# A language-model tower block on one core: first norm one step further ahead, bias as a matmul, work moved off ScalarE

## What was changed

- The embedding's norm and the first norm run for tile i + 3 in step i, not i + 2; the pipeline begins at step -3 (23 steps). Its output h lies in six buffers, not two, and PE still transposes xn of tile i + 2 in step i.
- The projection's bias is no longer added to h on POOL (hb); it is one more f16 matmul in the projection's sum, of rows prepared once on VectorE before the steps. The residual reads h.
- The factor of the scores is multiplied into the queries; the scaling of the negated maxima on VectorE goes, and the four maxima come one after another.
- Evacuating the keys goes from ScalarE (after the second group of exponentials) to VectorE (after the statistics of the first norm).
- Halves of expert weights: those of the common experts in the steps -1, 2, 5, 8, 11, 14, 16, 17; those of the unique experts among the expert tiles 8 and 11 to 17. They have a staging tile of their own, w1_f.

```diff
-            for i in range(-2, NT + 4):
+            for i in range(-3, NT + 4):
...
+        at_step = {i: n for n, i in enumerate((-1, 2, 5, 8, 11, 14, 16, 17))}
+        at_tile = {i: 2 * E + n for n, i in enumerate((8, 11, 12, 13, 14, 15, 16, 17))}
...
@@ gpsimd
-                j = i + 2
+                j = i + 3
                 if within(j, NT):
                     rstd_of(0, j + 1)
                     rstd_of(1, j + 1)
                     upto(pool, s_T, j - 1)
-                    centred(xn[:, par, :], h[:, par, :], 1, j + 1, s_xn)
+                    centred(xn[:, j % 2, :], h[:, j % HB, :], 1, j + 1, s_xn)
...
-                    upto(pool, s_h2, j - 3)
-                    pool.tensor_tensor(wide(hb[:, ds(j % 4, 1), :]), h[:, par, :], bproj_sb[:, :],
-                                       ALU.add).then_inc(s_hb, 1)
@@ scalar
-                        act_e.wait_ge(s_nmax, 2 * i + r // 2 + 1)
+                        act_e.wait_ge(s_max, RG * i + r + 1)
...
-                                                   bias=negmax[:, r, c:c + 1], scale=SCORE)
+                                                   bias=negmax[:, r, c:c + 1], scale=1.0)
...
-                if has_piece(i):
...
+                if i in at_step:
+                    piece_hi(at_step[i])
                 exps(0)
                 exps(1)
-                if within(i + 1, NT):
-                    act_e.wait_ge(s_K, i + 2)
-                    upto(act_e, s_S[RG - 1], i)
-                    act_e.activation(k_sb[:, 1 - par, :], bank[:, T_BANK, 0:QC], ACT.Copy,
-                                     scale=UN).then_inc(s_k, 1)
                 exps(2)
...
+                if t in at_tile:
+                    piece_hi(at_tile[t])
@@ vector
-                j, k = i + 2, i + 1
+                j, k = i + 3, i + 1
...
-                        dve.tensor_reduce(rawmax[:, r, :], bank[:, r, 0:QC].rearrange("p (c k) -> p c k", c=CH),
+                        upto(dve, s_P[r], i)
+                        dve.tensor_reduce(negmax[:, r, :], bank[:, r, 0:QC].rearrange("p (c k) -> p c k", c=CH),
                                           AX, ALU.max, negate=True).then_inc(s_max, 1)
...
-                maxima(0)
-                maxima(1)
+                for r in range(RG):
+                    maxima(r)
...
-                scaled(0, 2)
...
-                maxima(2)
-                maxima(3)
...
-                scaled(2, RG)
                 if within(j, NT):
-                    bn_stats(1, h[:, par, :], s_h, j + 1)
+                    bn_stats(1, h[:, j % HB, :], s_h, j + 1)
                 if within(j, NT):
                     bn_aggr(1, j + 1, s_xn, 2 * j)
+                if within(k, NT):
+                    dve.wait_ge(s_K, k + 1)
+                    upto(dve, s_S[RG - 1], i)
+                    dve.tensor_scalar(k_sb[:, 1 - par, :], bank[:, T_BANK, 0:QC], UN, None, ALU.mult).then_inc(s_k, 1)
...
-                        in1=wide(hb[:, ds((i - 2) % 4, 1), :]), op0=ALU.mult, op1=ALU.add).then_inc(s_h2, 1)
+                        in1=h[:, (i - 2) % HB, :], op0=ALU.mult, op1=ALU.add).then_inc(s_h2, 1)
...
@@ tensor
-                        ins = five(bank[:, V_BANK, D:2 * D],
-                                   ((a0h, hi), (a0h, lo), (a0l, hi), (a1h, mix), (a1l, mix)))
+                        to = bank[:, V_BANK, D:2 * D]
+                        pe.matmul(to, row_xs[:, :], bias_rows[:, :], start=True, stop=False)
+                        for lhs, rhs in ((a0h, hi), (a0h, lo), (a0l, hi), (a1h, mix)):
+                            pe.matmul(to, lhs, rhs, start=False, stop=False)
+                        ins = pe.matmul(to, a1l, mix, start=False, stop=True)
```

More of the change, by code:

```diff
@@ L39 @@
 CAP = N // E
+HB = 6
 TC = NT + E - 1
@@ L112, in build @@
         w_tmp = sb("w_tmp", [P, AC], F16)
-        stage = sb("stage", [P, 2, WE], F32)
+        stage = sb("stage", [P, 4096], F32)
+        w1_f = sb("w1_f", [P, 2, 2 * F], F32)
         e_w = sb("e_w", [P, 2 * E, W1], F16)
@@ L121, in build @@
         hg = sb("hg", [P, D], F32)
-        h = sb("h", [P, 2, D], F32)
-        hb = sb("hb", [P, 4, D], F32)
+        h = sb("h", [P, HB, D], F32)
+        row_xs = sb("row_xs", [P, P], F16)
+        bias_f = sb("bias_f", [P, 2, D], F32)
+        bias_h = sb("bias_h", [P, 2, D], F16)
+        bias_m = sb("bias_m", [P, 2, D], F32)
+        bias_rows = sb("bias_rows", [P, D], F16)
         stats = sb("stats", [P, 3, 6], F32)
@@ L137, in build @@
         o_t = sb("o_t", [P, QC], F32)
-        rawmax = sb("rawmax", [P, RG, CH], F32)
         negmax = sb("negmax", [P, RG, CH], F32)
@@ L195, in build @@
         scv = sb("scv", [P, NT], F32)
-        st = stage[:, :, :].rearrange("p a n -> p (a n)")
+        st = stage
         oh_s = st[:, 0:N // 2].bitcast(F16).rearrange("p (t s) -> p t s", t=NT)
@@ L235, in build @@
         s_mneg = [sem(f"s_mneg{n}") for n in range(3)]
-        s_hg, s_h, s_hb, s_xn = sem("s_hg"), sem("s_h"), sem("s_hb"), sem("s_xn")
+        s_hg, s_h, s_bias, s_xn = sem("s_hg"), sem("s_h"), sem("s_bias"), sem("s_xn")
         s_T, s_Thi, s_Tlo = sem("s_T"), sem("s_Thi"), sem("s_Tlo")
@@ L241, in build @@
         s_S = [sem(f"s_S{r}") for r in range(RG)]
-        s_max, s_nmax = sem("s_max"), sem("s_nmax")
+        s_max = sem("s_max")
         s_P = [sem(f"s_P{r}") for r in range(RG)]
@@ L267, in steps @@
         def steps(engine, body):
-            for i in range(-2, NT + 4):
+            for i in range(-3, NT + 4):
                 body(i, i % 2)
-        def has_piece(i):
-            return within(i, 4 * E)
+        at_step = {i: n for n, i in enumerate((-1, 2, 5, 8, 11, 14, 16, 17))}
+        at_tile = {i: 2 * E + n for n, i in enumerate((8, 11, 12, 13, 14, 15, 16, 17))}
         def lookup(engine, found, first, n):
@@ L303, in _, with load_first, load_second @@
             sp.dma_start(b1_sb[:, :, :], b1).then_inc(s_biases, 16)
-            def load_expert(x):
-                if x == 1:
-                    sp.wait_ge(s_wsplit, 2)
+            def load_first(x):
                 upto(sp, s_esplit, 2 * (x - 1))
-                sp.dma_start(stage[:, 1 - x % 2, 0:2 * F], wexp[:, x * WE:x * WE + 2 * F]).then_inc(s_exp[x % 2], 16)
+                sp.dma_start(w1_f[:, x % 2, :], wexp[:, x * WE:x * WE + 2 * F]).then_inc(s_exp[x % 2], 16)
+            def load_second(x):
                 sp.dma_start(e_2[:, x, :], wexp[:, x * WE + 2 * F:(x + 1) * WE]).then_inc(s_exp2, 16)
             sp.wait_ge(s_word, 16 * 2)
-            load_expert(0)
+            load_first(0)
+            load_first(1)
             def body(i, par):
-                if has_piece(i + 1) and par == 1 and i > 0:
-                    load_expert((i + 1) // 2)
+                if at_step.get(i - 1, 0) in (1, 3):
+                    load_first(at_step[i - 1] // 2 + 2)
+                if within(i - 1, 4 * E) and par == 1:
+                    load_second((i - 1) // 2)
                 if within(i - 2, NT):
@@ L330, in _ @@
             sp.dma_start(wide(b2_sb[:, :, :]), b2.broadcast_to([P, 2 * E * D])).then_inc(s_b2, 16)
+            for x in range(E, 2 * E):
+                load_first(x)
         @block.gpsimd
@@ L401, in body @@
                         pool.wait_ge(s_word, 16 * (j + 2))
-                        embed(j + 2, par)
-                    upto(pool, s_h2, j - 3)
-                    pool.tensor_tensor(wide(hb[:, ds(j % 4, 1), :]), h[:, par, :], bproj_sb[:, :],
-                                       ALU.add).then_inc(s_hb, 1)
+                        embed(j + 2, j % 2)
                 if within(i - 2, NT):
@@ L470, in _, with piece_hi @@
             act_e.wait_ge(s_dconst, 1)
+            def piece_hi(n):
+                x = n // 2
+                act_e.wait_ge(s_exp[x % 2], 16 * (x // 2 + 1))
+                if n % 2 == 0:
+                    act_e.activation(e_w[:, x, 0:F], w1_f[:, x % 2, 0:F], ACT.Copy, scale=XS).then_inc(s_ehi, 1)
+                else:
+                    upto(act_e, s_esplit, n - 1)
+                    act_e.activation(masked[:, :], w1_f[:, x % 2, F:2 * F], ACT.Copy,
+                                     scale=low_rows[:, :]).then_inc(s_ehi, 1)
             def body(i, par):
@@ L578, in _ @@
             dve.wait_ge(s_v, 1)
-            dve.tensor_scalar(low_heads[:, :], low_heads_i[:, :], UN / HD, None, ALU.mult).then_inc(s_dconst, 1)
+            dve.tensor_scalar(low_heads[:, :], low_heads_i[:, :], UN * SCORE / HD, None, ALU.mult).then_inc(s_dconst, 1)
             dve.wait_ge(s_whi, 1)
@@ L596, in bn_aggr, with piece_lo @@
                 dve.bn_aggr(out=mv[:, n, :], in_=stats[:, n, :]).then_inc(s_mv[n], 1)
+            def piece_lo(n):
+                x = n // 2
+                dve.wait_ge(s_ehi, n + 1)
+                high = masked[:, :] if n % 2 else e_w[:, x, 0:F]
+                stt(out=e_w[:, x, F + n % 2 * F:2 * F + n % 2 * F], in0=w1_f[:, x % 2, n % 2 * F:(n % 2 + 1) * F],
```

(51 more changed lines are left out.)

## What the kernel has to compute

```python
h = layer_norm(word_emb[ids] + pos_emb + type_emb[types]) * gamma + beta
n = norm(h)                                   # first norm of the block
q, k, v = split(n @ w_qkv.T)
p = softmax(q @ k.T * HEAD_DIM ** -0.5)
h = h + (p @ v) @ w_proj.T + b_proj
x = norm(h)                                   # second norm
# each token goes to one common expert; tokens over its capacity also to a unique one
h = h + common(x) + dropped * unique(x)       # expert: gelu(x @ W1 + b1) @ W2 + b2
```

## Where the time went without the edit

| | |
|---|---|
| median of 3 runs | 392.55 us (386.99, 392.55, 393.7) |
| profiled execution: time, span | 388.86 us, 387.1 us |
| busy share of the span | PE 76%, DVE 54%, ACT 52%, POOL 58% |
| 100 to 140 us, busy us of 40 | PE 31.47, DVE 25.57, ACT 28.87, POOL 31.38 |
| 260 to 300 us, busy us of 40 | PE 37.35, DVE 25.10, ACT 18.36, POOL 24.21 |

### Its profile

The page is one execution under the profiler, slowest core; times in us unless marked ns, Lnnn a source line. Parts: engine busy times, 40 slices in busy tenths (PEclk is TensorE's granted clock), DMA queues, the critical chain, the costliest instruction groups (busy, mean ns, idle before and its releaser), DMA issues.

```text
span 387.1 us, 10040 instructions
## 1 busy us (share of the span) xinstructions
PE 293.8 (76%) x3502; PEld 264.3 (68%) x3502; DVE 209.7 (54%) x616; ACT 200.2 (52%) x600; POOL 225.3 (58%) x343
## 2 busy tenths in 40 slices
PE   0058779887777789777864049999799989999970
PEld 0047567775666667666643039999699889999970
DVE  0527566664676674665553846777944344343420
ACT  1117766775778775777862015444445445454520
POOL 4677657787677776854124062655756756766341
PEclk9999988998999998999995558999989999999995
DMA  6270013315051523323003021333223322442000
GB/s 183 35 286 13 12 22 102 101 36 166 24 178 36 152 63 76 119 81 120 27 31 123 1 63 34 53 53 64 36 47 64 49 43 50 57 61 45 0 3 0
DMA packets 17665, 26.21 MB, mean 68 GB/s; under 512 B 4400, under 2 KB 14096, under 8 KB 17616
## 3 DMA queue, kind: packets, MB, share of 16 engines
q0 software_dynamic: 8832, 8.28, 13.5%
q1 hardware_dynamic: 8784, 17.29, 13.2%
HBM read 19.65 MB, written 7.01 MB: 69 GB/s over the span
## 4 chain that ended last, share of the span: by engine, by line
PE 49%; POOL 21%; DVE 12%; issue 10%; DMA 3%; ACT 2%; DVEq 0%; SPq 0%; POOLq 0%; ACTq 0%
PE bank L907 17%; PE bank L1125 17%; PE bank L982 5%; POOL rstd L377 4%; POOL xn L384 4%; POOL we L365 4%; PE bank L901 3%; PE bank L927 2%; POOL vare L373 2%; PE bank L902 2%; DVE rawmax L604 2%; POOL we L363 2%; DVE stats L590 1%; POOL mneg L375 1%; ACT probs L478 1%
## 5 line engine op out<-in xcount | busy, mean ns | idle before, releaser
L445 POOL DMA_INDIRECT out<-y,idx_out x34 | 55.3, 1627 | 53.5 <-DVE y L862 50.9
L1125 PE MATMUL bank<-e,stage 128*128 x408 | 73.8, 331 | 0.7 <-DVE yb L858 0.7
L562 ACT ACTIVATE stage<-bank,b_sb 128x128 f32<-128x128 f32 x204 | 57.0, 365 | 32.9 <-PE bank L907 32.8
L1125 PEld LDWEIGHTS bank<-e,stage 128*128 128x128 f32 x408 | 65.5, 190 | 1.0 <-issue 1.0
L478 ACT ACTIVATE probs<-bank,negmax 128x128 f32<-128x128 f32 x192 | 56.0, 395 | 16.9 <-DVE negmax L612 16.7
L907 PE MATMUL bank<-xg_hi,w 128*128 128x128 f16 x612 | 63.8, 225 | 0.0
L907 PE MATMUL bank<-xg_lo,w 128*128 128x128 f16 x408 | 61.6, 225 | 0.0
L907 PEld LDWEIGHTS bank<-xg_hi,w 128*128 128x128 f16 x612 | 54.0, 101 | 0.4
L433 POOL DMA_INDIRECT xg<-xrows,idx_in x34 | 35.7, 1051 | 26.6 <-DVE idx_in L800 16.6
L901 PE MATMUL bank<-ident,xn 128*128 128x128 f32 x32 | 11.0, 345 | 47.8 <-POOL xn L384 47.8
L604 DVE TENSOR_REDUCE rawmax<-bank 128x3 f32<-128x384 f32 x64 | 32.5, 549 | 24.1 <-PE bank L927 24.1
(11 more groups left out here) (181 smaller groups left out, 719.0 us busy)
## 6 DMA issues: line engine op xcount, KB each, us to landing
stage<-in_wexp SPq DMA_DIRECT2D x8, 768.0 KB, 4.6
e<-in_wexp SPq DMA_DIRECT2D x8, 576.0 KB
xrows<-xn SPq DMA_DIRECT2D x16, 128.0 KB, 1.7
out<-h SPq DMA_DIRECT2D x16, 96.0 KB
stage<-in_wqkvp SPq DMA_DIRECT2D x2, 576.0 KB, 5.5
b_sb<-in_b SPq DMA_DIRECT2D x1, 768.0 KB, 4.6
xg<-xrows,idx_in POOLq DMA_INDIRECT x34, 2.8
out<-y,idx_out POOLq DMA_INDIRECT x34, 3.5
```

The costliest lines, as they stand in the source:

```text
L445: pool.indirect_dma_start(out=out, out_offset=bass.IndirectOffsetOnAxis(ap=idx_out[:, o:o + 1], axis=0), in_=y[:, o % YB, :], in_offset=No ...
L562: ins = act_e.activation(act[:, par, f * P:(f + 1) * P], bank[:, 2 * par + half, (f % 3) * P:(f % 3 + 1) * P], ACT.Gelu, bias=b1_sb[:, ds( ...
L1125: ins = pe.matmul(to, act[:, 1 - par, c * P:(c + 1) * P], wide(e_2[:, ds(found[o], 1), c * D:(c + 1) * D]), start=(c == 0), stop=(c == FC ...
```

## Forecast, written ahead of the run

GpSimd's loop was taken to set the pace, 10.69 us a step. The terms -10.5 - 3.5 + 5 + 1.5 = -7.5 us gave 385 us, with 377 to 392 for 8 in 10.

## Measured

The edit saved 3.5% of the run time.

The changed kernel takes 374.87 us (median of 4 runs, 374.04 to 378.13); the kernel before, run beside it, 390.38 us (4 runs, 386.99 to 393.7). The medians differ by 15.5 us. The ratio, with the run of 393.7 us left out as a slow one, is 0.965 with a 95% interval of 0.953 to 0.976. The forecast was 385 us, and its range of 377 to 392 us does not contain the result.

The account below looks back on a forecast made before the run.

Parts of the forecast that it names:

- GpSimd's loop: Pipeline over tiles: chain from h to next h through GpSimd, 10.69 us a step, shortened by 0.75 us over 14 steps, -10.5 us.
- the loop of TensorE, VectorE and ScalarE: Scores to scores, 9.45 us without a first norm; gets shorter, showing only in the last three softmax steps, -3.5 us.
- The fill: Pipeline start: one more norm, 7.97 us, before the first scores, some 3 us of it overlapped; +5 us.
- strongest way to slower: Keys' evacuation behind h ties GpSimd's loop to TensorE's; step stays 10.69 us, about 400 us; slower by over 2%: 0.06.
- Last steps: Last three steps with softmax: keys off ScalarE and earlier first exponentials save 3.5 us, an estimate.
- late halves: Halves of weights in steps 16 and 17 add about 1.5 us; those among the expert tiles fall into idle time.

Follow-up runs that it names:

- ScalarE's part of the change alone: Against the kernel before: score factor in the queries, keys on VectorE, halves of weights moved; first norm for tile i + 2 and bias on GpSimd kept; 382.23 us, ratio 0.983.

## Looking back

### Why the prediction was wrong

**The main cause of the measured outcome is two parts of about equal weight.** One is hb, the adding of the projection's bias, taken from GpSimd's loop: with the bias back on GpSimd alone the kernel takes 381.23 us instead of 374.87, 6.4 us more. The other is the score factor in the queries, with which the scaling of the maxima on VectorE goes and the four maxima come one after another: with that undone alone it takes 380.12 us, 5.3 us more. The scaling and the order of the maxima were only undone together, so what each of the two is worth alone is not shown. Running the first norm a tile further ahead, the distance, is worth about 2 us (376.89 us without it, near the spread of the runs), and moving keys and halves of weights nothing (372.96 us with both put back). The parts don't add up to 15.5 us exactly: what one part is worth depends on the others. With keys and halves as before the change, score factor and order of the maxima make the difference between 381.93 and 372.96 us. Of the 10 us between the 385 us forecast and 374.87, 2.2 us lie in the kernel before, which took 392.55 us when the forecast was made and 390.38 us beside the changed kernel.

**The step that failed: the scaling was priced as a short link of GpSimd's loop, and the first twelve steps were forecast from that loop alone.** The forecast gave hb and the scaling together 0.75 us a step for 14 steps, -10.5 us; less hb's 0.63 us that leaves 0.12 us a step or 1.7 us for the scaling, which with the order of the maxima was worth 5.3 us. It also said that the loop of TensorE, VectorE and ScalarE would show only in the last three steps. Measured, the first twelve steps between scores gained 15.6 us, 6.5 of them in the first three; there, with the norm a tile ahead, the steps of tile 1 and 2 take 8.18 us each, shorter than GpSimd's loop (9.7 us in the quiet middle steps), and with the scaling put back 9.44 and 9.45 us. As a link of GpSimd's loop the scaling cost nothing: the statistics begin 0.46 us after h before the change, with the scaling between them, and 0.45 us after h without it. In the two kernels with ScalarE's other parts as before, norm ahead and bias as a matmul, h follows h after 10.05 us with the scaling and 10.08 us without it. What cost was its place. VectorE takes its instructions in order; the second scaling, 0.16 us of work, stood behind h, which waits for GpSimd, and the first scaling and the second pair of maxima behind the reciprocals, which wait for TensorE. So exponentials whose maxima were there waited too: 1.14 us in the step of tile 0 with the scaling put back, and at the end the exponentials began 2.56 us after the scores instead of 1.56. The forecast did have this in words ("gets its first exponentials earlier"), but counted it in three steps.

**hb was sized rightly, for the reason given.** Off the chain it was forecast at 0.63 us a step; put back alone it lengthened the nine middle steps by 0.74 us each. Running a tile further ahead did not hide it, as argued: GpSimd still stops for h and its statistics on VectorE in each step. Steps at full clock show the loop's parts. From h to h they take 10.69 us before the change; 10.33 us with hb but no split of weights in the step (the kernel with ScalarE's part of the change alone); 10.05 to 10.08 us with a split but no hb; and 9.69 to 9.70 us in the changed kernel's steps without either. So hb is 0.63 us of the 10.69 and a split 0.36 us.

**The middle steps gave more than the loop, and the rest is mostly slack.** Between scores they fell by 1.01 us a step, 98.76 to 89.66 us in all. Before, two of them held a stretch in which TensorE was granted half clock (the lower of its two levels, 1.2 and not 2.4 GHz), and the step around it was longer. This is the view by windows, each from one h to the next, before the change (window and its length in us, busy us of PE, PEld, DVE, ACT and POOL with counts, granted clock, DMA share, GB/s):

```profile
86.66:99.01 12.35, 9.79 (x113) 7.74 (x112) 6.94 (x22) 7.56 (x23) 8.25 (x16) 0.86 0.48 148
99.01:109.69 10.68, 8.72 (x119) 7.37 (x117) 7.01 (x24) 7.98 (x25) 8.23 (x16) 1.00 0.12 23
```

after it (neither of the two steps has a split of weights):

```profile
95.72:105.63 9.91, 8.27 (x100) 6.63 (x101) 6.49 (x20) 5.07 (x17) 7.46 (x15) 0.83 0.16 35
105.63:115.33 9.70, 9.62 (x127) 8.21 (x126) 6.57 (x21) 7.84 (x23) 7.25 (x15) 1.00 0.37 97
```

and in the changed kernel without the tile of distance (both steps with a split):

```profile
111.04:121.60 10.56, 8.37 (x116) 7.25 (x115) 7.24 (x22) 6.71 (x22) 8.09 (x15) 1.00 0.14 33
141.08:153.16 12.08, 9.88 (x116) 8.09 (x115) 7.24 (x22) 6.79 (x21) 8.09 (x15) 0.86 0.31 83
```

A step at a mean clock of 0.86 is 1.67 us longer before and 1.52 us longer without the distance, and with it, at 0.83, 0.21 us. In the other kernels such steps are 0.9 to 1.0 us longer without the distance (three, with ScalarE's part of the change alone), 0 to 0.05 us with it and the bias back on GpSimd (three), but 1.2 us with it and the scaling put back (one). That is what the distance buys in the middle: GpSimd is mostly not held up when TensorE is slow. Each kernel was profiled once, and the profiles hold none to three such stretches in the middle steps, so differences of a microsecond or two between two profiles can come from there. The forecast took the 10.69 us of the quiet steps for all of them.

**The fill was sized rightly, but only in part for the reason given.** It was forecast at +5 us, one more norm less an overlap, and measured +5.18. The first scores came at 28.87 us before the change, at 28.90 with the keys moved but the norm not ahead, at 30.31 with the norm ahead but keys (and halves) back on ScalarE, and at 34.05 with both. So neither costs over 1.5 us alone; together the keys stand, on VectorE, behind the h of a further tile. The forecast's strongest way to slower, in which keys behind h tie GpSimd's loop to TensorE's and the step stays at 10.69 us, had seen that place; it costs at the start, and the step did not stay at 10.69 us. Nor do earlier first scores pay by themselves: with keys and halves put back they come 3.7 us earlier, and the first three steps take 3.1 us longer.

**Last steps and late halves** came to -4.4 and +1.1 us where -3.5 and +1.5 were forecast. The 1.3 us that the expert tiles gained stay open: in the profiles of the other kernels they take 157.7 to 159.2 us, and no one part goes with it. Keys and halves were not tried apart.

### What to carry to other kernels

A short instruction can cost far more than its duration when it stands in its engine's queue behind one that waits for another engine, and a third engine waits for it. Look for such small links, and take them out or move them ahead of the wait: two scalings, 0.3 us of work a step, with the order of the maxima around them, were worth 5 us here. Work on an engine whose loop sets the step cost its full time here though that engine ran a tile further ahead (0.63 us forecast, 0.74 us a step measured); the distance paid mainly where TensorE was slow. Take a step's length from all steps of a stage, the disturbed and the first ones too, not from a clean one in the middle.

### What the runs showed of the hardware

A split of weights on VectorE with both inputs in SBUF holds up GpSimd when the two meet. Timeline of the changed kernel, GpSimd's xn in a step with such a split and in one without:

```profile
87.59 1.70 POOL L394 TENSOR_SCALAR xn<-h,mneg,rstd 128x192 f32<-128x192 f32 x2 [0.17 <-PE bank L922]
87.60 0.94 DVE L610 SCALAR_TENSOR_TENSOR e_w<-w_f,e_w 128x768 f16<-128x768 f32 x1
...
98.13 0.88 POOL L394 TENSOR_SCALAR xn<-h,mneg,rstd 128x192 f32<-128x192 f32 x2 [0.17 <-PE bank L922]
```

The pair of instructions takes 1.70 us beside the split and 0.88 us without one. The Trainium skill, page "SBUF — State Buffer", section "Who interferes with whom", says that a VectorE instruction with two SBUF inputs contends with a GpSimd instruction that reads SBUF; the trace agrees, with 0.82 us lost for 0.94 us of the split. This goes with what moving the halves gained in the middle steps, next to nothing. In the kernel with keys and halves put back each step has a split, which begins 0.46 us ahead of the pair and makes it 1.24 us, and h follows h after 10.08 us; in the changed kernel h follows h after 9.7 to 9.9 us without a split and 10.5 us with one, 10.05 us on average over three steps.
